# Two stages receive their input already normalised, turned and split; the last projection's sums in six banks

**Profile.** How to read it: one execution, slowest core, us unless ns; L and a number is a source line. 1 busy time by engine, 2 the same in 40 slices (tenths; PEclk the granted TensorE clock), 3 DMA queues, 4 the chain that set the end, 5 groups by cost and what they waited for, 6 DMA issues and landing times. The chain is left out here.

```text
span 2239.6 us, 43859 instructions
## 1 busy us (share of the span) xinstructions
PE 1973.7 (88%) x16576; PEld 1203.4 (54%) x16576; DVE 1646.0 (73%) x3552; ACT 1152.1 (51%) x1706; POOL 1024.5 (46%) x918
## 2 busy tenths in 40 slices
PE   4679999998679979976899989998998999988998
PEld 4322323334555544442566667666676667777565
DVE  6568989884665678876888878887787788612655
ACT  3435677775335323322566666666675667710332
POOL 0020000011015326653688878887787788910222
PEclk8658999999779989997999999999999999999899
DMA  1250000000020015453677888878886775261000
GB/s 50 64 118 1 2 1 1 2 2 9 7 95 1 1 39 150 124 157 90 107 77 77 78 110 79 75 76 102 77 75 76 77 69 65 49 245 76 1 20 19
DMA packets 207040, 142.27 MB, mean 64 GB/s; under 512 B 128556, under 2 KB 181692, under 8 KB 201984
## 3 DMA queue, kind: packets, MB, share of 16 engines
q1 hardware_dynamic: 206272, 139.15, 39.8%
q10 hardware_dynamic: 576, 0.53, 0.1%
HBM read 76.06 MB, written 46.53 MB: 55 GB/s over the span
## 5 line engine op out<-in xcount | busy, mean ns | idle before, releaser
L1763 POOL TENSOR_TENSOR attn_low<-attn_prob,attn_high 128x1024 f16<-128x1024 f32 (+2 forms) x448 | 604.7, 1370 | 167.2 <-ACT attn_prob L1882 138.4
L1882 ACT ACTIVATE attn_high<-attn_shift 128x1024 f16<-128x1024 f32 (+2 forms) x448 | 320.4, 715 | 327.6 <-DVE attn_shift L1836 236.1
L1934 PE MATMUL attn_o_ps<-attn_v,attn_high 128*128 128x129 f16 x2176 | 393.9, 221 | 24.5 <-POOL attn_low L1763 14.4
L1935 PE MATMUL attn_o_ps<-attn_v,attn_high 128*128 128x128 f16 x2176 | 394.0, 222 | 5.7 <-issue 5.6
L1936 PE MATMUL attn_o_ps<-attn_v,attn_low 128*128 128x129 f16 x2176 | 393.1, 220 | 1.2 <-issue 1.1
L872 DVE TENSOR_REDUCE attn_part<-attn_ring_ps 128x1 f32<-128x512 f32 (+3 forms) x576 | 340.7, 653 | 57.1 <-PE attn_ring_ps L969 30.8
L1791 DVE TENSOR_REDUCE attn_part<-attn_max_ps 128x1 f32<-128x512 f32 x384 | 262.2, 685 | 99.1 <-PE attn_max_ps L1898 61.0
L938 ACT ACTIVATE attn_prob<-attn_score_ps 128x1024 f32<-128x1024 f32 (+3 forms) x320 | 269.0, 898 | 115.4 <-PE attn_score_ps L999 114.8
L1836 DVE TENSOR_TENSOR attn_shift<-attn_score_ps,attn_row 128x1024 f32<-128x1024 f32 (+1 forms) x376 | 303.9, 822 | 20.8 <-PE attn_score_ps L1914 18.1
L1882 ACT ACTIVATE attn_prob<-attn_shift 128x1024 f32<-128x1024 f32 (+2 forms) x448 | 315.9, 705 | 0.0
L1898 PE MATMUL attn_max_ps<-attn_kk,attn_q 128*128 128x512 f16 (+3 forms) x640 | 228.4, 359 | 53.1 <-DVE attn_part L1791 21.0
(11 more groups left out here) (215 smaller groups left out, 3124.7 us busy)
## 6 DMA issues: line engine op xcount, KB each, us to landing
qk_scr<-qkv_qk SPq DMA_DIRECT2D x80, 256.0 KB
attT_scr<-attn_attT SPq DMA_DIRECT2D x64, 256.0 KB, 3.2
attn_row<-row_scr SPq DMA_DIRECT2D x62, 256.0 KB
attn_q<-qk_scr SPq DMA_DIRECT2D x15, 1024.0 KB, 16.1
wo_attT<-attT_scr SPq DMA_DIRECT2D x15, 1024.0 KB, 10.5
v_scr<-qkv_v SPq DMA_DIRECT2D x16, 256.0 KB
attn_v<-v_scr SPq DMA_DIRECT2D x8, 512.0 KB, 13.9
f_wqkv_raw<-in_wqkv SPq DMA_DIRECT2D x1, 3072.0 KB
```

Of the source, the lines that this page charges most:

```text
L1763: ins = pool.tensor_tensor(low[:, u % plan.RING, s, off:CHUNK], prob[:, u % 2, s, off:CHUNK], high[:, u % plan.RING, s, off:CHUNK], ALU.su ...
L1882: ins = act.activation(out, shift[:, u % 2, s, off:CHUNK], ACT.Exp, scale=SCALE)
L1934: pe.matmul(o_ps[:, t, 0:VO], ph, vh, start=start, stop=False, skip_group_check=True)
L1935: pe.matmul(o_ps[:, t, 0:D1], ph, vl, start=False, stop=False, skip_group_check=True)
```

**Timings so far.**

| what | value |
|---|---|
| median of 3 runs | 2241.56 us (2238.05 to 2251.99) |
| the profiled execution's own time | 2241.38 us |
| its span | 2239.6 us |
| PE busy | 1973.7 us, 88% |
| DVE busy | 1646.0 us, 73% |
| ACT busy | 1152.1 us, 51% |
| POOL busy | 1024.5 us, 46% |
| stage f4's matmuls begin / stage ends | about 640 us / 798 us |
| stage qkv1's matmuls begin | 815 us |
| stage wo1 ends / stage f6's matmuls begin | 2066 us / 2083 us |

**Reference program.**

```python
x = x + 0.5 * L0_ffn(layernorm(x))
x = x + L0_attn(layernorm(x))
x = x + 0.5 * L0_ffn(layernorm(x))
x = x + 0.5 * L1_ffn(layernorm(x))       # stage f4
x = x + L1_attn(layernorm(x))            # stages qkv1, attn1, wo1
x = x + 0.5 * L1_ffn(layernorm(x))       # stage f6

def layernorm(x, eps=1e-5):
    return (x - mean(x)) / sqrt(var(x) + eps)

def L1_attn(x):                          # 16 heads of 128, 4 key/value heads, causal
    q, k, v = split(x @ Wqkv)            # Wqkv: 256 x 3072
    q, k = rotary(q), rotary(k)
    return softmax_causal(q @ k.T / sqrt(128)) @ v @ Wo    # Wo: 2048 x 256

def L1_ffn(x):                           # 8 experts of width 128, top 2, and a shared one
    scores = softmax(x @ gate_w.T)
    dw = scores at the top 2 of (scores + gate_b), else 0
    h = silu(x @ W1[e].T) * (x @ W3[e].T)
    return sum_e dw[e] * (h[e] @ W2[e].T) + shared(x)
```

**Patch.** A new class, `PiecesAhead`, holds the input of the next stage. The stage that makes x (f4 for qkv1, wo1 for f6) takes each chunk, once its last addition is done, through scales, normalisation (two tiles on VectorE, two on ScalarE), transposes and the two pieces. In f4 the scales and the normalisation of chunk c stand three turns after the chunk's last turn (turns 11, 20 and 29), and the two halves are turned before the first matmuls of the two turns after the next (13 and 14, 22 and 23, 31 and 32), both through one new bank; the last chunk follows the loop, through two banks of the hidden layer. In wo1 chunk c-1 is turned in the middle of chunk c, through two banks, and the sums go round six banks. qkv1 and f6 lose their opening part.

```diff
--- before.py
+++ after.py
@@ -263,6 +263,97 @@
                                    self.xn[:, c * CT + j, h * P:(h + 1) * P], self.k.ident[:, :])
             ins.then_inc(self.turned, 1)
         pe.wait_ge(self.low, 2 + CHUNKS * KD)
+
+
+class PiecesAhead:
+
+
+
+
+    def __init__(self, m, k):
+        self.k = k
+        self.xn = m.sb("ahead_xn", [P, 2, CT, D])
+        self.xT = m.sb("ahead_xT", [P, 2, KD, T], F16)
+        self.mv = m.sb("ahead_mv", [P, TILES, 2])
+        self.std, self.r0, self.vr, self.half = (m.sb("ahead_" + n, [P, TILES]) for n in ("std", "r0", "vr", "half"))
+        self.steps = m.sem("ahead_steps")
+        self.stats = m.sem("ahead_stats")
+        self.var_ready = m.sem("ahead_var")
+        self.rooted = m.sem("ahead_rooted")
+        self.scaled = m.sem("ahead_scaled")
+        self.xn_dve = m.sem("ahead_xn_dve")
+        self.xn_act = m.sem("ahead_xn_act")
+        self.turned = m.sem("ahead_turned")
+        self.high = m.sem("ahead_high")
+        self.low = m.sem("ahead_low")
+
+    def open(self, dve, banks):
+        self.dve_steps = Steps(dve, self.steps)
+        dve.sem_inc(self.low, banks)
+
+    def scale(self, dve, c):
+
+        k, mv, r0, vr, half, s = self.k, self.mv, self.r0, self.vr, self.half, self.dve_steps
+        at = slice(c * CT, (c + 1) * CT)
+        dve.wait_ge(self.stats, c + 1)
+        for t in range(c * CT, (c + 1) * CT):
+            dve.bn_aggr(mv[:, t, :], k.bn[:, t, :]).then_inc(self.var_ready, 1)
+        dve.wait_ge(self.var_ready, (c + 1) * CT)
+        s.link(dve.tensor_scalar(vr[:, at], mv[:, at, 1], EPS, None, ALU.add))
+        dve.wait_ge(self.rooted, c + 1)
+        s.link(dve.reciprocal(r0[:, at], self.std[:, at]))
+        s.link(dve.tensor_tensor(half[:, at], r0[:, at], r0[:, at], ALU.mult))
+        s.link(dve.tensor_tensor(half[:, at], half[:, at], vr[:, at], ALU.mult))
+        s.link(dve.tensor_scalar(half[:, at], half[:, at], -0.5, 1.5, ALU.mult, ALU.add))
+        s.link(dve.tensor_tensor(k.rstd[:, at], r0[:, at], half[:, at], ALU.mult))
+        dve.scalar_tensor_tensor(out=k.shift[:, at], in0=mv[:, at, 0], scalar=-1.0, in1=k.rstd[:, at],
+                                 op0=ALU.mult, op1=ALU.mult).then_inc(self.scaled, 1)
+        dve.wait_ge(self.scaled, c + 1)
+
+    def apply_dve(self, dve, c):
+        k = self.k
+        if c >= 2:
+            dve.wait_ge(self.turned, (c - 1) * KD)
+        for j in range(CT // 2):
+            t = c * CT + j
+            ins = dve.tensor_scalar(self.xn[:, c % 2, j, :], k.x[:, t, :], k.rstd[:, t:t + 1], k.shift[:, t:t + 1],
+                                    ALU.mult, ALU.add)
+        ins.then_inc(self.xn_dve, 1)
+
+    def root(self, act, c):
+        at = slice(c * CT, (c + 1) * CT)
+        act.wait_ge(self.var_ready, (c + 1) * CT)
+        act.activation(self.std[:, at], self.mv[:, at, 1], ACT.Sqrt, bias=self.k.eps[:, 0:1]).then_inc(self.rooted, 1)
+
+    def apply_act(self, act, c):
+        k = self.k
+        act.wait_ge(self.scaled, c + 1)
+        if c >= 2:
+            act.wait_ge(self.turned, (c - 1) * KD)
+        for j in range(CT // 2, CT):
+            t = c * CT + j
+            ins = act.activation(self.xn[:, c % 2, j, :], k.x[:, t, :], ACT.Identity, scale=k.rstd[:, t:t + 1],
+                                 bias=k.shift[:, t:t + 1])
+        ins.then_inc(self.xn_act, 1)
+
+    def turn(self, pe, c, h, bank):
+
+        pe.wait_ge(self.xn_dve, c + 1)
+        pe.wait_ge(self.xn_act, c + 1)
+        pe.wait_ge(self.low, c * KD + h + 1)
+        for j in range(CT):
+            ins = pe.transpose(bank[:, j * P:(j + 1) * P], self.xn[:, c % 2, j, h * P:(h + 1) * P],
+                               self.k.ident[:, :])
+        ins.then_inc(self.turned, 1)
+
+    def make_high(self, act, c, h, bank):
+        act.wait_ge(self.turned, c * KD + h + 1)
+        act.activation(self.xT[:, 0, h, c * CHUNK:(c + 1) * CHUNK], bank, ACT.Copy).then_inc(self.high, 1)
+
+    def make_low(self, dve, c, h, bank):
+        at = slice(c * CHUNK, (c + 1) * CHUNK)
+        dve.wait_ge(self.high, c * KD + h + 1)
+        dve.tensor_tensor(self.xT[:, 1, h, at], bank, self.xT[:, 0, h, at], ALU.subtract).then_inc(self.low, 1)
 
 
 class Weights:
@@ -1125,7 +1216,10 @@
 LATE = 2
 
 
-def ffn1(nc, k, a, name, w13_pieces, w2_pieces, gw_pieces, prefetch=(), last=False):
+BEFORE_TURN = 3
+
+
+def ffn1(nc, k, a, name, w13_pieces, w2_pieces, gw_pieces, prefetch=(), made=None, ahead=None):
 
     with ExitStack() as stack:
         m = Core(nc, stack, name)
@@ -1150,7 +1244,11 @@
         lg_ps = m.ps("lg_ps", [P, TILES, E1])
         h_ps = m.ps("h_ps", [P, 2, 2, CHUNK])
         y_ps = m.ps("y_ps", [P, CT, D])
-        nd = NormedPieces(m, k, y_ps[:, :, :].rearrange("p (b t) d -> p b (t d)", b=2))
+        nd = None if made else NormedPieces(m, k, y_ps[:, :, :].rearrange("p (b t) d -> p b (t d)", b=2))
+        xT = made.xT if made else nd.xT
+        last = ahead is None
+        if ahead:
+            next_ps = m.ps("next_ps", [P, CHUNK])
         loaded = m.sem("loaded")
         shared_set = m.sem("shared_set")
         lg_done = m.sem("lg_done")
@@ -1183,6 +1281,9 @@
                 sp.wait_ge(stored, 16 * CHUNKS)
 
         turns = [(t // X1, t % X1) for t in range(CHUNKS * X1)]
+        ended = {(c + 1) * X1 - 1 + BEFORE_TURN: c for c in range(CHUNKS - 1)} if ahead else {}
+        turned = {at + 2 + h: (c, h) for at, c in ended.items() for h in range(KD)}
+        last_turned = [(CHUNKS - 1, h, h_ps[:, h, 0, :]) for h in range(KD)] if ahead else []
 
         @block.gpsimd
         def _(pool):
@@ -1202,8 +1303,11 @@
             dve.sem_inc(y_used, CT)
             dve.memset(dw[:, :, E1:X1], 0.5 / W_SCALE).then_inc(shared_set, 1)
             dve.wait_ge(shared_set, 1)
-            nd.norm(dve)
+            if nd:
+                nd.norm(dve)
             dve.wait_ge(loaded, 16)
+            if ahead:
+                ahead.open(dve, 1)
 
             def wide(ap):
                 return bcast(ap.rearrange("p (c o) -> p c o", o=1), [P, TILES, E1])
@@ -1246,7 +1350,9 @@
 
                 if e == X1 - 1 and not last:
                     dve.wait_ge(y_used, (t + 2) * CT)
-                    take_stats(dve, k, c * CT, CT)
+                    ins = take_stats(dve, k, c * CT, CT)
+                    if ahead:
+                        ins.then_inc(ahead.stats, 1)
 
             gating(Steps(dve, steps))
             for t in range(len(turns)):
@@ -1257,13 +1363,27 @@
                                          in1=act1[:, t % 2, :], op0=ALU.mult, op1=ALU.mult).then_inc(hid_ready, 1)
                 if t >= LATE:
                     add_y(t - LATE)
+                if t in ended:
+                    ahead.scale(dve, ended[t])
+                    ahead.apply_dve(dve, ended[t])
+                if t in turned:
+                    c, h = turned[t]
+                    ahead.make_low(dve, c, h, next_ps[:, :])
             for t in range(len(turns) - LATE, len(turns)):
                 add_y(t)
+            if ahead:
+                ahead.scale(dve, CHUNKS - 1)
+                ahead.apply_dve(dve, CHUNKS - 1)
+            if ahead:
+                dve.sem_inc(ahead.low, 1)
+            for c, h, bank in last_turned:
+                ahead.make_low(dve, c, h, bank)
 
         @block.scalar
         def _(act):
             act.sem_inc(act_ready, 2)
-            nd.make_pieces(act)
+            if nd:
+                nd.make_pieces(act)
             act.wait_ge(lg_ready, 1)
             act.activation(el[:, :, :], lg[:, :, :], ACT.Exp, scale=1 / W_SCALE).then_inc(el_ready, 1)
 
@@ -1282,16 +1402,28 @@
                 for weights in prefetch:
                     if t in weights.turns:
                         weights.split_high(act, weights.turns.index(t))
+                if t in ended:
+                    ahead.root(act, ended[t])
+                    ahead.apply_act(act, ended[t])
+                if t in turned:
+                    c, h = turned[t]
+                    ahead.make_high(act, c, h, next_ps[:, :])
+            if ahead:
+                ahead.root(act, CHUNKS - 1)
+                ahead.apply_act(act, CHUNKS - 1)
+            for c, h, bank in last_turned:
+                ahead.make_high(act, c, h, bank)
 
         @block.tensor
         def _(pe):
             pe.sem_inc(y_done, 2)
-            nd.turn(pe)
+            if nd:
+                nd.turn(pe)
 
 
             for t in range(TILES):
                 for step, (kt, px, pw) in enumerate(product(range(KD), range(2), range(2))):
-                    ins = pe.matmul(lg_ps[:, t, :], nd.xT[:, px, kt, t * P:(t + 1) * P], gw[:, pw, kt, :],
+                    ins = pe.matmul(lg_ps[:, t, :], xT[:, px, kt, t * P:(t + 1) * P], gw[:, pw, kt, :],
                                     start=(step == 0), stop=(step == KD * 4 - 1))
             ins.then_inc(lg_done, 1)
 
@@ -1301,7 +1433,7 @@
                 for n in range(2):
```

(75 more changed lines are left out.)

**Effect.** About level: a run takes 0.42% more time than it did.

The kernel takes 2251.81 us with the change (median of 20 runs, 2241.68 to 2263.01) against 2244.28 us before (20 runs, 2227.05 to 2254.98). The ratio is 1.0042, 95% interval 1.0022 to 1.0062: slower by 0.4%. The medians are 7.5 us apart. The profiled span, of one execution each, went from 2239.6 to 2249.9 us, 10.3 us more.

The account below looks back on a forecast made before the run. The prediction took TensorE to bound both loops and summed +20 - 6 + 6 - 9.4 = +10.6 us. It forecast 2251 us, range 2237 to 2262.

Parts of the forecast that it names:

- The largest term: In the feed-forward loop before the second projection: 6 us for each of three chunks, perhaps 2 more, 20 us lost.
- the last projection's: In the last projection: three chunks' transposes enter TensorE's stream at about 2 us each, 6 us given back.
- One bank for both halves: In f4's loop: second half's transposes wait for VectorE's additions and subtraction, about 2.4 us of TensorE idle per chunk.
- Late VectorE and ScalarE: In f4's loop: table loads of 1.28 us each; TensorE waits about 1.6 us more for normalised tiles and late additions.
- The transposes: In f4's loop and the last projection: about 2 us of TensorE time for each chunk.
- The start of the second projection: Gap of 17.2 us shrinks, but first rotation waits for cos and sin, landing 6.3 us later: about 6 us saved.
- The start of the last feed-forward: Before the last feed-forward's gate matmuls: only one chunk left, some 7.5 us instead of 16.9, 9.4 us saved.
- The six banks: In the last projection: six banks should cost nothing, since VectorE is mostly idle.
- The strongest way to the other side: Loop's slack hides the waits, only transposes remain (6 us per stage), time ends near 2236 us; no separate chance given.

**Why the prediction was right.**

The forecast was 2251 us, from a sum of four terms: 20 us lost in the loop of f4 (the feed-forward before the second projection), 6 saved at the start of the second projection, 6 lost in the last projection, 9.4 saved at the start of the last feed-forward, together 10.6 us more. Measured: 2251.81 us. By the spans of the two traces it is 10.3 us more, by the medians 7.5 (2251.81 against 2244.28), and the interval of the ratio, 1.0022 to 1.0062, allows 5 to 14.

The direction and the mechanism were right, and the closeness is in part luck. The largest term was 3.0 us too small (23.0 measured), the last projection's 4.8 too large (1.2 measured), and these two mostly cancelled. The other two came out as 5.2 and 9.4 us. What no term covered adds 0.7 us. The absolute time is closer than the sum: 2241.56, the median known at the time, and 10.6 make 2252.2, and the median before became 2244.28 with more runs.

- Main cause. The kernel is slower because the loop of f4, where TensorE before waited only some 8 us in 158, took 181.0 us instead of 158.0. With this stage and the projection after it put back as before, the loop took 157.9 and 158.0 us again in two profiles, while the shorter start of the last feed-forward stayed. The whole kernel then took 0.9998 and 0.9985 of the time before (intervals up to 1.0026 and 1.0006), so it was no longer measurably slower. The forecast was 20 us lost; 23.0 were.
- One bank for both halves. I expected the second half's transposes to wait 2.4 us for each of three chunks, behind VectorE's additions and subtraction, and 2 us more where a weight split follows: 9.2 in all. They waited 2.44 us for two of the chunks and 4.6 us for the one with the weight split, 9.5 us in all. With the second half turned one turn later, and nothing else changed, this wait vanished and the loop took 171.0 us, 10.0 less.
- Late VectorE and ScalarE. I expected 1.6 us for each chunk, 4.8 in all. TensorE waited 5.2 us for normalised tiles and 1.3 us more than before (8.7 against 7.4) for additions, 6.5 in all. Leaving out the square root, and with it the two table loads, took the loop with the second half later from 171.0 to 168.0 us. These waits can't be moved away by turning later: with both halves later the transposes never waited, but the waits for the additions grew from 10.1 to 17.5 us and the loop took 175.4 us.
- The transposes were sized wrongly. I took 2 us for a chunk from a busy time of eight transposes at the start of a stage, where the clock is at 1.2 GHz (0.50 in the windows of that stretch) and each half waits for a bank. Within a running stream, four took 0.46 us (695.11 to 695.57) and eight 0.87 (2029.65 to 2030.52): 2.8 us in f4's loop and 2.6 in the last projection, where 6 and 6 were forecast.
- The last projection grew by 1.2 us and not by those 2.6, because TensorE's clock rose earlier in this profile. After the stage's first matmul it stayed at 0.50 for over 5 us in the profile of the kernel before and for 2 us in that of the kernel after, and the first 96 matmuls took 11.75 us instead of 13.13, 1.4 less. In the other profiles of the new projection they took 11.8 to 12.7 us, and the stage 88.9 to 89.8. So this part of the agreement is chance.
- The clock was left out. With two of the waits, of 4.6 and 3.0 us, the granted clock fell to 0.50, between 705 and 710 and between 743 and 747 us. The first time twelve matmuls took 4.28 us instead of 2.59. The second time four transposes took 0.88 us instead of 0.46 and the twelve matmuls behind them 3.71. That is 3.2 us more. With it the parts add up: 9.5 + 6.5 + 2.8 + 3.2 = 22.0 of 23.0 us. So within the loop's 20 us, too, transposes taken too dear (6 against 2.8) stood in for a clock put at nothing.
- The start of the second projection. Forecast: 6 us saved, as cos and sin come too late. The gap before the first matmul fell by 8.9 us, and VectorE's first rotation then waited 3.7 us longer, 5.2 net. With the first rows of both tables loaded ahead of the rest, the rotation began 3.3 us after the matmul instead of 6.7, so the load was the wait. From the first rotation to the last it is 179.3 us before and 179.2 after, although TensorE then had a start of 6.7 us instead of 3.0: an earlier TensorE alone moves nothing there.
- The start of the last feed-forward. Forecast: 9.4 us saved; measured 16.9 to 7.5, 9.4. The six banks cost nothing: in the last projection TensorE shows no wait for the additions.
- Outside the forecast. There are 1.7 us less ahead of f4, 2.1 more between the last rotation and the last projection, and 0.3 more elsewhere, 0.7 together. The attention takes up most of the second stretch. It took from 921.6 to 989.3 us in this study's profiles, so a difference of 2 us in it can't be laid on the change.

The strongest way to the other side, that the loop's slack hides the waits and only the transposes remain, is refuted by the list of waits: 14.7 us of new waits of the transposes (9.5 and 5.2), beside 2.8 us of transposes.

**What to carry to other kernels.**

Work taken from a gap between stages and put into a loop costs little more than its own time (2.8 us of transposes here, in 23.0) only where the loop's limiting engine gets it ready made. Give the new step a place in the order after everything it waits for has surely ended, and do the same for its next use of the same bank (one number in the schedule was worth 10 us here). Moving it later still does not help when the engines that feed it are late for the old work as well. When a stage's opening shrinks, look at what used to load behind it.

**What the runs showed that was not expected.**

VectorE's smallest instructions stretched until GpSimd's had ended. Timeline of f4 after, second chunk:

```profile
736.42 4.08 POOL L389 TENSOR_TENSOR wo<-f_wo_raw,wo 128x2048 f16<-128x2048 f32 x1 [2.44 <-ACT f_wo_raw L384]
...
739.43 1.09 DVE L302 TENSOR_SCALAR a_ahead_vr<-a_ahead_mv 128x4 f32<-128x4 f32 x1
...
740.58 1.15 POOL L1294 TENSOR_TENSOR f_hid_pieces<-f_hid,f_hid_pieces 128x512 f16<-128x512 f32 x1
740.77 0.98 DVE L305 TENSOR_TENSOR a_ahead_half<-a_ahead_r 128x4 f32<-128x4 f32 x1
741.78 0.16 DVE L306 TENSOR_TENSOR a_ahead_half<-a_ahead_half,a_ahead_vr 128x4 f32<-128x4 f32 x1
```

On four elements a row they otherwise take 0.17 and 0.16 us. Here the first ends at 740.52, as GpSimd's instruction does (740.50), and the second at 741.75 beside 741.73. That is 0.9 + 0.8 = 1.7 us, and TensorE's wait for the normalised tiles was 3.04 us in this chunk, 1.28 in the first and 0.91 in the third, where these instructions took 0.16 to 0.18 us each. No run took GpSimd's instruction away, so the cause is read from the matching ends alone. The additions into x, with one input from PSUM, kept their 1.65 us under the same GpSimd instruction. The page "GPSIMD Engine Reference" of the Trainium skill (section "8. Key points") says that GpSimd shares its SBUF interfaces with VectorE and contends with VectorE instructions that have two SBUF inputs or use a two-port mode; the second row agrees, and whether the first ran in such a mode no run here shows.

Changing tables cost ScalarE only the load of 1.28 us: in the first chunk the load of Silu's table ran from 695.02 to 696.30, directly behind the normalisation, and Silu began at 696.32. The page "ScalarE: Activation LUTs" of the Trainium skill (section "What ACT_TABLE_LOAD costs") gives some 2.7 us for a change with its drain; the trace shows 1.3, and this text goes by the trace.

The attention, the same in all runs, took 921.6 to 989.3 us. The DMA engines' busy share in it was 0.62 and 0.63 in the two shortest profiles and 0.70 to 0.73 in the six others, with nearly the same counts of instructions. The share sets the two of 922 us apart, but not the two of 958 to 960 us (0.72 and 0.71) from the four of 983 to 989. It was not tested as a cause.
